# Two corner tables written from SBUF inside the preceding stages, instead of through a DRAM image after them

## The chip, the cores and the metric

The program runs on one core of a Trainium2 chip. The metric is the device time of one execution in microseconds, which is the time of that one core. Engines are TensorE (PE, its weight loads PEld), VectorE (DVE), ScalarE (ACT), GpSimd (POOL) and SyncE (SP), which here only starts DMAs and waits.

## The reference

The input `x` is (4, 64, 48, 48) in f32: four images, 64 channels, 48 x 48 cells. Four layers follow, each a mixer over the image and then a feed-forward part per cell, both with a layer norm ahead and a residual sum behind:

```python
x = x + L2_conv(ln_c(x), pw_w, off_w, off_b, dw_w)         # layer 2
t = to_tokens(x); t = t + L2_ffn(ln_t(t), gate_w, gate_b, W1, b1, W2, b2); x = from_tokens(t)
x = x + L3_conv(ln_c(x), w_off, b_off, w_dcn, b_dcn)       # layer 3
```

Layers 0 to 2 have the same feed-forward part, a mixture of eight experts (64 to 128 to 64 channels, GELU between), of which each cell takes its two likeliest. The mixer of layer 2 multiplies the normed cells by `pw_w` (64 x 64), and by `off_w` (18 x 64) plus `off_b` for 9 offsets in y and x a cell; it reads the product of `pw_w` at the 9 shifted places by bilinear interpolation, which needs four neighbouring cells each, and sums the nine with the depthwise weights `dw_w`. The mixer of layer 3 gets offsets and a mask from a 3 x 3 convolution of the normed cells, reads the normed cells at nine shifted places in the same way, and multiplies the result by `w_dcn` (a deformable convolution). Its feed-forward part works on the half of the cells that a router picks.

## The kernel before

The running sum `X` stays in SBUF as [128 partitions, 72 slots, 64 channels] f32. A partition is one block of 12 rows by 6 columns of an image (4 images, 4 blocks down, 8 across); a slot is one cell of the block, row by row. Feed-forward stages go through the 72 slots in nine chunks of eight slots.

A program is a row of stages, each with its own names (`l1f` is the feed-forward part of layer 1) and a barrier at its end. The stages that matter here, in order:

- `l1f`, the mixture of layer 1 (`mixture_ffn`). For each chunk: norm (DVE, with the inverse root by a power on POOL, line 711), transposes of the normed cells on PE into PSUM (`l1f_ps_turn`, line 890), gate and softmax, and for each of two halves and eight experts an "up" product of two passes (lines 924 and 925, into `l1f_ps_hidden`) and GELU on ACT; then for each slot a "down" product of eight matmuls (line 934, into `l1f_ps_expert`), scaled and summed by DVE (lines 806 and 829). PSUM has eight banks: four hold hidden values, two the transposes, two the experts' results. The ups of one half stand between the downs of the half before it, three experts to a slot. The order on each engine is the order of the code, and semaphores tie the engines.
- `l2a`: norm of all cells (`LayerNorm`), transposes, the product with `pw_w` and `off_w` side by side (`l2a_both`, 82 columns), and the result written to a DRAM image with a zero edge (`write_image`).
- `l2c` (`corner_points`): DVE works out index and four weights for 648 points a partition (9 for each slot). SP meanwhile loads each block with a one-cell rim back from the image (16 DMAs), ACT spreads it into rows of four neighbouring cells (1 KB a row), and SP writes these as the corner table in DRAM (line 1571, 64 DMAs).
- `l2f`: POOL reads table rows by indirect DMA, one DMA a point and 648 in all (line 1683), DVE weighs them, PE and DVE sum them; chunk by chunk the mixture of layer 2 runs behind, with a norm of its own.
- `l3a`: norm of all cells; on PE the convolution's weights (line 1953), transposes of the normed cells with a rim (`HaloSlots`, line 1051) and the 3 x 3 convolution for offsets and mask (line 1980, from what ACT copies at line 2005); beside it an image of the normed cells, its load with the rim and the second corner table, whose copies are shared between ACT and POOL. `l3c` is `corner_points` again. `l3g` gathers from the second table and multiplies by `w_dcn`.

The chunk loops of the mixture stages run as one loop on the device for the chunks in the middle and as written-out code at the ends.

## Time and profile before

| | us |
|---|---|
| median of 3 runs (lowest to highest) | 3961.67 (3956.61 to 3966.16) |
| the profiled execution | 3953.09 |
| its span in the trace | 3951.3 |
| mean granted TensorE clock, share of full | 0.752 |

Busy time of that span: PE 2420.4 us (61%), DVE 2337.0 us (59%), POOL 1690.9 us (43%), ACT 825.9 us (21%). In the trace the stages lie so:

| stage | from | to | us | PE busy | DVE busy | POOL busy | ACT busy |
|---|---|---|---|---|---|---|---|
| l1f | 1340.0 | 1603.6 | 263.6 | 245.5 | 216.7 | 17.5 | 125.7 |
| l2a | 1604.5 | 1674.0 | 69.5 | 41.0 | 32.5 | 13.1 | 14.5 |
| l2c | 1674.7 | 1818.3 | 143.6 | 0.0 | 24.6 | 0.0 | 16.4 |
| l2f | 1818.4 | 2728.3 | 909.9 | 627.0 | 546.4 | 636.6 | 132.9 |
| l3a | 2729.5 | 2930.0 | 200.5 | 127.4 | 38.7 | 27.4 | 36.4 |
| l3c | 2930.0 | 2963.0 | 33.0 | 0.0 | 26.2 | 0.1 | 2.2 |
| l3g | 2963.0 | 3830.0 | 867.0 | 400.6 | 545.9 | 642.4 | 108.6 |

Busy time is a mean over a stage and says nothing of which engine ends last in it. How to read the rows further down: a row of a timeline is one instruction (or several alike, "x4"), with its start, its length, its engine and source line, what it writes and reads, and in brackets how long its engine had been idle and what ended that; "SPq" is the queue of SP, where a row is the starting of a DMA and not its transfer.

### The profile page before, as it was taken

The numbers are of one execution on the slowest core, as the hardware profiler recorded it, in microseconds if no ns is written. First come the engines' busy times: TensorE is split into PE (matmuls) and PEld (weight loads), VectorE is DVE, ScalarE is ACT, GpSimd is POOL, SyncE is SP. The second block draws the span as 40 slices with busy tenths as digits, with TensorE's granted clock in tenths as the row PEclk, the third lists the DMA queues.
The fourth block names the chain that finished last, engine by engine and source line by source line (L and its number), as shares of the span: only waits on it lengthen the run. The fifth ranks groups of instructions, "written<-read, shape, count | busy, mean of one in ns | idle before, by whom it ended". The sixth has DMA issues, their size and how long they took to land. (4 is left out here: it accounts for less than half of the span.)

```text
span 3951.3 us, 38335 instructions
## 1 busy us (share of the span) xinstructions
PE 2420.4 (61%) x13640; PEld 1866.5 (47%) x13640; DVE 2337.0 (59%) x2861; ACT 825.9 (21%) x1310; POOL 1690.9 (43%) x1501
## 2 busy tenths in 40 slices
PE   3868996961777899602667777776642454444451
PEld 2768995960333689501244444445212443334341
DVE  5983886121999488522456666667025666666656
ACT  2242542011332255210011111112110111111110
POOL 2000002001888100104777777762007777777730
PEclk7986997985898899755778888887875555555555
DMA  1000000014000000144333333330433333333321
GB/s 27 1 1 10 0 0 10 1 29 48 0 0 0 9 0 0 33 86 105 105 94 103 102 102 102 102 93 7 80 75 114 102 102 102 102 101 100 102 64 25
DMA packets 95353, 221.30 MB, mean 56 GB/s; under 512 B 35212, under 2 KB 47140, under 8 KB 94485
## 3 DMA queue, kind: packets, MB, share of 16 engines
q0 software_dynamic: 62208, 169.95, 14.9%
q1 hardware_dynamic: 33045, 50.05, 6.8%
q8 instruction: 59, 0.97, 0.1%
q14 instruction: 41, 0.34, 0.0%
HBM read 190.95 MB, written 28.96 MB: 56 GB/s over the span
## 5 line engine op out<-in xcount | busy, mean ns | idle before, releaser
L1683 POOL DMA_INDIRECT l3g_rows<-l_table,l_index x648 | 627.3, 968 | 196.9 <-issue 195.3
L1683 POOL DMA_INDIRECT l2f_rows<-l_table,l_index x648 | 620.5, 958 | 197.3 <-issue 194.3
L1733 PE MATMUL l2f_ps_sampled<-l2f_rows,ident 128*128 128x512 f32 (+1 forms) x1152 | 376.8, 485 | 243.0 <-DVE l2f_rows L1701 178.4
L1349 POOL TENSOR_TENSOR l1w_point<-l1w_hat_x,l1w_hat_a 128x1296 f32<-128x1296 f32 x100 | 291.6, 2956 | 348.9 <-ACT l1w_hat_x L1310 234.5
L1733 PEld LDWEIGHTS l2f_ps_sampled<-l2f_rows,ident 128*128 128x128 f32 x1152 | 199.3, 209 | 419.0 <-DVE l2f_rows L1701 247.7
L1394 PE MATMUL l1w_ps_acc<-l1w_part,ident 128*128 128x384 f32 x600 | 236.4, 542 | 198.0 <-DVE l1w_part L1369 198.0
L1707 DVE TENSOR_REDUCE l3g_sampled<-l3g_rows 128x576 f32<-128x2304 f32 x72 | 293.3, 4074 | 2.5
L1394 PEld LDWEIGHTS l1w_ps_acc<-l1w_part,ident 128*128 128x128 f32 x600 | 118.2, 209 | 316.1 <-DVE l1w_part L1369 220.7
L1701 DVE TENSOR_TENSOR l2f_rows<-l2f_rows,l2f_ps_near_weight 128x2304 f32<-128x2304 f32 x72 | 183.5, 2548 | 110.2 <-DMA l2f_rows<-l_table,l_index 109.6
L2110 PE MATMUL l3g_ps_turn<-ident,l3g_sampled 128*128 128x128 f32 (+1 forms) x360 | 93.0, 422 | 234.7 <-DVE l3g_sampled L1707 234.7
L2118 PE MATMUL l3g_ps_out<-l_taps_w,l3g_sampled_t 128*128 128x64 f32 (+1 forms) x720 | 182.4, 424 | 61.2 <-ACT l3g_sampled_t L2156 61.2
L1701 DVE TENSOR_TENSOR l3g_rows<-l3g_rows,l3g_ps_near_weight 128x2304 f32<-128x2304 f32 x72 | 183.2, 2545 | 52.4 <-DMA l3g_rows<-l_table,l_index 52.0
L2118 PEld LDWEIGHTS l3g_ps_out<-l_taps_w,l3g_sampled_t 128*128 128x128 f32 (+1 forms) x720 | 160.8, 318 | 101.5 <-ACT l3g_sampled_t L2156 81.2
L984 ACT ACTIVATE l2f_hidden<-l2f_ps_hidden,l2f_b_t 128x512 f32<-128x512 f32 x144 | 93.3, 685 | 515.1 <-PE l2f_ps_hidden L925 515.0
L2110 PEld LDWEIGHTS l3g_ps_turn<-ident,l3g_sampled 128*128 128x128 f32 (+1 forms) x360 | 62.5, 207 | 245.9 <-DVE l3g_sampled L1707 163.6
L1369 DVE TENSOR_TENSOR l1w_part<-l1w_v_halo,l1w_ps_share 128x1152 f32<-128x1152 f32 x100 | 135.3, 1353 | 72.7 <-DMA l1w_v_halo<-v_image 68.9
L1380 DVE TENSOR_REDUCE l1w_ps_share<-l1w_point 128x144 f32<-128x1296 f32 x100 | 150.3, 1503 | 0.0
L934 PEld LDWEIGHTS l2f_ps_expert<-l2f_w,l2f_hidden 128*128 128x128 f32 x1152 | 142.0, 194 | 3.4
L934 PEld LDWEIGHTS l1f_ps_expert<-l1f_w,l1f_hidden 128*128 128x128 f32 x1152 | 140.5, 193 | 4.0
L2123 PE MATMUL l3g_ps_turn<-ident,l3g_parts 128*128 128x128 f32 x72 | 17.7, 428 | 202.9 <-DVE l3g_parts L2216 202.9
L934 PEld LDWEIGHTS l0f_ps_expert<-l0f_w,l0f_hidden 128*128 128x128 f32 x1152 | 140.0, 192 | 3.8
L934 PE MATMUL l2f_ps_expert<-l2f_w,l2f_hidden 128*128 128x64 f32 x1152 | 138.1, 274 | 0.0
(527 smaller groups left out, 5157.2 us busy)
## 6 DMA issues: line engine op xcount, KB each, us to landing
l2f_rows<-l_table,l_index POOLq DMA_INDIRECT x648
l3g_rows<-l_table,l_index POOLq DMA_INDIRECT x648
l_table<-l2c_table_rows SPq DMA_DIRECT2D x64, 144.0 KB
l_table<-l3a_table_rows SPq DMA_DIRECT2D x64, 144.0 KB
l1w_v_halo<-v_image SPq DMA_DIRECT2D x16, 320.0 KB
l2c_table_halo<-l_image SPq DMA_DIRECT2D x16, 182.0 KB
l3a_table_halo<-l_image SPq DMA_DIRECT2D x16, 182.0 KB
load_x_channels<-in_x SPq DMA_DIRECT2D x4, 576.0 KB
```

The lines of the kernel that those rows point to most:

```text
L934: mm = pe.matmul(ps_y[k % 2][:, e], hidden[:, e, k * P:(k + 1) * P], w2[:, e], start=False, stop=(e == E_N - 1))
L984: act.activation(hidden[:, e, half * BANK:(half + 1) * BANK], ps_h[e % NH_BUF][:], ACT.Gelu, bias=b1_t[:, e:e + 1])\
L1349: pool.tensor_tensor(point[n % 2][:], hat_x[e][:], hat_a[(q * N + d) % 2][:], ALU.mult).then_inc(s["point"], 1)
L1369: dve.tensor_tensor(part[n % 2][:].rearrange("p (i m c) -> p i m c", i=QR, c=HD), v_h[:, q * QR + d:(q + 1) * QR + d, e * HEADS:(e + BX) * ...
L1380: dve.tensor_reduce(share[:, n % 2 * QS * HEADS:(n % 2 + 1) * QS * HEADS], point[n % 2][:].rearrange("p s (h k) -> p (s h) k", k=K2), AX, ...
L1394: mm = pe.matmul(acc[:, i, 0:BX * C], ident[:], part[n % 2][:, i * BX * C:(i + 1) * BX * C], start=(m == 0), stop=(m == NSTEP - 1))
L1683: pool.indirect_dma_start(out=self.rows[s % NBUF][:, k], out_offset=None, in_=self.table, in_offset=bass.IndirectOffsetOnAxis(ap=self.inde ...
L1701: dve.tensor_tensor(rows, rows, w.unsqueeze(2).to_broadcast([P, K2 * CORNERS, C]), ALU.mult).then_inc(self.weighed, 1)
L1707: return dve.tensor_reduce(self.sampled[n % 2][:], self.rows[n][:].rearrange("p k (r c) -> p k c r", c=C), AX, ALU.add)\
L1733: mm = pe.matmul(out, self.ident[:], self.gather.rows[n][:, points, q * C:(q + 1) * C], start=(q == 0), stop=(q == CORNERS - 1))
L2110: mm = pe.transpose(ps_t[k % 2][0:cols.stop - cols.start, m * P:(m + 1) * P], v[:, cols], ident[:])
L2118: mm = pe.matmul(ps_o[k % 2][:, 0:C], vt[k % 2][rows, m], taps_w[rows, m], start=(m == 0), stop=(m == NPAIR - 1))
```

## The change

Three things change together.

First the corner table's layout. It is now ordered as SBUF is: a row of the table is 648 + 72 x partition + slot, 1 KB (four neighbouring cells), and 9864 rows with zeros ahead and behind. Each cell of SBUF is written to the four rows in which it is a neighbour, by SP straight from SBUF: six DMAs for each of the 12 rows of a block (`write_table_row`), two of 128 x 5 pieces of 512 B and four of 128 pieces of 256 B. So 1792 pieces and 786,432 B go out for each of 12 rows, 72 DMAs a table. Both images, their loads with the rim and the copies for the table are gone. The index of a point needs eight more DVE steps.

Second, layer 2's norm, its product and its table (`PointwiseNext`) move into the chunk loop of `l1f`, two chunks behind; the stage `l2a` is gone. PSUM there is now three banks for hidden values, one for transposes, two for experts and two for the new work. The ups stand two experts to a slot.

Third, layer 3's norm and table (`TableNext`) move into `l2f`; `l3a` keeps the weights, the transposes with the rim and the convolution. The chunk loops are written out in all three mixture stages.

```diff
+LEAD = (NX + 1) * S
+TABLE_ROWS = LEAD + P * S
+ROW_WRITES = 6
+def write_table_row(sp, table, x, i, sem):
+    at = lambda p, row, j, r, c: (LEAD + p * S + row * BX + j) * CORNERS * C + (2 * r + c) * C
+    own = x[:, i * BX:(i + 1) * BX]
+    for r, row, p in ((0, i, 0), (1, i - 1, 0) if i else (1, BY - 1, -NX)):
+        pairs = bass.AP(tensor=own.tensor, offset=own.offset, ap=[own.ap[0], [C, BX - 1], [1, 2 * C]])
+        put = lambda where, dims: bass.AP(tensor=table.tensor, offset=table.offset + where, ap=[[S * CORNERS * C, P]] + dims)
+        sp.dma_start(put(at(p, row, 0, r, 0), [[CORNERS * C, BX - 1], [1, 2 * C]]), pairs).then_inc(sem, 16)
+        sp.dma_start(put(at(p, row, BX - 1, r, 0), [[1, C]]), own[:, BX - 1]).then_inc(sem, 16)
+        sp.dma_start(put(at(p - 1, row, BX - 1, r, 1), [[1, C]]), own[:, 0]).then_inc(sem, 16)
...
+    def sync_start(self, sp):
+        sp.dma_start(self.pw[:], self.A["L2_conv_pw_w"]).then_inc(self.loaded, 16)
+        sp.dma_start(self.off_w[:], self.A["L2_conv_off_w"]).then_inc(self.loaded, 16)
+        sp.dma_start(self.dw_raw[:], self.A["L2_conv_dw_w"].rearrange("c y x -> c (y x)")).then_inc(self.dw_loaded, 16)
+        sp.wait_ge(self.zeroed, 1)
+        for t in self.tables:
+            for first in (0, TABLE_ROWS - LEAD):
+                rows = t[first:first + LEAD].rearrange("m n -> (m n)").rearrange("(p n) -> p n", p=P)
+                sp.dma_start(rows, self.zeros[:]).then_inc(self.cleared, 16)
+        sp.wait_ge(self.one, 4)
+        sp.dma_start(self.both[C:C + 1, C:], self.A["L2_conv_off_b"].unsqueeze(0)).then_inc(self.bias_loaded, 16)
...
+    def tensor_taps(self, pe):
...
+        pe.wait_ge(self.bias_loaded, 16)
...
+    def turn(self, pe, m):
+        pe.wait_ge(self.norm.ready, m // 2 + 1)
+        pe.wait_ge(self.copied, m) if m else pe.wait_ge(self.taps_ready, 1)
+        for k in range(self.HALF):
+            mm = pe.transpose(self.ps_t[0:C, k * P:(k + 1) * P], self.xn[:, m * self.HALF + k], self.ident[:])
+        mm.then_inc(self.turned, 1)
+
+    def project(self, pe, m):
+        pe.wait_ge(self.copied, m + 1)
+        if m:
+            pe.wait_ge(self.points, m)
+        for k in range(self.HALF):
+            mm = pe.matmul(self.ps_o[:, k], self.xt[m % 2][:, k], self.both[:], start=True, stop=True)
+        mm.then_inc(self.made, 1)
+
...
+    def sync(self, sp):
+        sp.wait_ge(self.cleared, 16 * 2 * len(self.tables))
+        for i in range(BY):
+            sp.wait_ge(self.points, -(-(i + 1) * BX // self.HALF))
+            write_table_row(sp, self.table, self.xp, i, self.written)
...
+class TableNext:
+    def __init__(self, st, X, xn, table, table_written, var, rstd):
+        self.xn, self.table, self.written = xn, table, table_written
+        self.norm = NormOfChunks(st, X, xn, var, rstd)
+
+    def sync(self, sp):
+        for i in range(BY):
+            sp.wait_ge(self.norm.ready, -(-(i + 1) * BX // CH))
+            write_table_row(sp, self.table, self.xn, i, self.written)
...
-        NH_BUF = 2 if sampling else 4
+        following = table_of(st, both_var[:, CH:], both_rstd[:, CH:]) if table_of else None
+        points = points_of(st, minus_half) if points_of else None
+        NH_BUF = 2 if sampling else 3 if points else 4
...
-        NT_BUF = 1 if sampling else 2
+        NT_BUF = 1 if sampling or points else 2
...
+            if points:
+                points.sync_start(sp)
+                points.sync(sp)
+            if following:
+                following.sync(sp)
...
+                if following:
+                    pool.tensor_tensor(both_rstd[:], both_var[:], minus_half[:], ALU.pow).then_inc(s["rstd"], 1)
+                else:
+                    pool.tensor_tensor(rstd, var, minus_half[:, 0:CH], ALU.pow).then_inc(s["rstd"], 1)
...
+                next_steps = points.vector(dve, i - 1) if points and i else ()
+                next_after = dict(zip((1, 4, 7), next_steps))
...
+            def follow(c):
+                following.norm.variance(dve, c).then_inc(s["var"], 1)
+                dve.wait_ge(s["rstd"], c + 3)
+                following.norm.scale(dve, c)
...
+                if following and i:
+                    dve.wait_ge(s["added"], 2 * i)
+                    following.norm.centre(dve, i - 1)
                 if sampling and not last_chunk:
                     norm(i + NORM_AHEAD, False)
+                elif following:
+                    follow(i - 1)
...
+            for i in range(NCH):
+                chunk(i, i < sampled_chunks, i == NCH - 1)
+            dve.wait_ge(s["added"], 2 * NCH)
+            if following:
+                following.norm.centre(dve, NCH - 1)
+                follow(NCH - 1)
+            if points:
+                for step in points.vector(dve, NCH - 1):
+                    step()
...
-            HIDDEN_AT = (range(0, 3), range(3, 6), range(6, 8), ())
+            HIDDEN_AT = (range(0, 2), range(2, 4), range(4, 6), range(6, 8)) if points else (range(0, 3), range(3, 6), range(6, 8), ())
             LOGITS_AT = {3: range(0, 2), 4: range(2, 4), 5: range(4, 6), 6: range(6, 8)}
 
             def chunk(i, sample, last_chunk=False):
 
                 for k in range(CH):
-                    down(i, k)
                     half = 1 - k // SLOTS
-                    if last_chunk and not half:
-                        continue
-                    for e in HIDDEN_AT[k % SLOTS]:
-                        up(i if half else i + 1, half, e)
+                    if not points:
+                        down(i, k)
+                    if half or not last_chunk:
+                        for e in HIDDEN_AT[k % SLOTS]:
+                            up(i if half else i + 1, half, e)
+                    if points:
+                        down(i, k)
+                        if i >= 2 and k in (0, 3):
+                            points.turn(pe, 2 * (i - 2) + k // 3)
+                        if i >= 2 and k in (2, 5):
+                            points.project(pe, 2 * (i - 2) + k // 3)
...
+                for m in range(2 * (NCH - 2), 2 * NCH):
+                    points.turn(pe, m)
+                    points.project(pe, m)
...
+            sp.wait_ge(table_written, 16 * ROW_WRITES * BY)
...
+            flat = base_y
+            link(dve.scalar_tensor_tensor(out=flat[:], in0=corner[0][:], scalar=float(BX), in1=corner[1][:], op0=ALU.mult, op1=ALU.add))
+            for a, (cells, jump) in enumerate(((BY, NX * S - BY * BX), (BX, S - BX))):
+                c = corner[a][:]
+                link(dve.tensor_scalar(whole[:], c, 1.0 / cells, None, ALU.mult))
+                link(dve.scalar_tensor_tensor(out=over[:], in0=whole[:], scalar=float(cells), in1=c, op0=ALU.mult, op1=ALU.is_gt))
+                link(dve.tensor_tensor(over[:], whole[:], over[:], ALU.subtract))
+                link(dve.scalar_tensor_tensor(out=flat[:], in0=over[:], scalar=float(jump), in1=flat[:], op0=ALU.mult, op1=ALU.add))
+            link(dve.tensor_scalar(index[:], flat[:], image_base[:, 0:1], None, ALU.add))
...
+        written = keep.sem("table_written")
+        table = nc.dram_tensor("l2_table", (TABLE_ROWS, CORNERS * C), F32).ap()
+        with Stage(nc, "l2x") as x:
+            off = x.sb("offsets", [P, S, 2 * K2])
+            xp = x.sb("xp", [P, S, C])
+            mixture_ffn(nc, "l1f", X, ident, rev_rank, A, 1,
+                        points_of=lambda st, minus_half: PointwiseNext(st, X, xp, off, dw, (table, table3), written, ident, minus_half, A))
+            corner_points(nc, "l2c", off, False, weight, index, A, written)
+
+        mixture_ffn(nc, "l2f", X, ident, rev_rank, A, 2, lambda st: DepthwiseSampling(st, X, table, index, weight, dw, ident),
+                    table_of=lambda st, var, rstd: TableNext(st, X, xn3, table3, written3, var, rstd))
...
-            xn = st.sb("xn", [P, S, C])
-            ln = LayerNorm(st, X, xn, 1e-6)
...
-                sp.wait_ge(ln.ready, NLN)
-                write_image(sp, image, xn, s["image"])
-                sp.wait_ge(s["edge"], 16 * 2 * B)
-                sp.wait_ge(s["image"], 16 * B * NY)
-                corner_table.sync(sp)
...
-                    if n % TABLE_EVERY == TABLE_EVERY - 1 and n // TABLE_EVERY < corner_table.pieces:
-                        corner_table.scalar(act, n // TABLE_EVERY)
...
+        with Stage(nc, "late") as late:
+            xn3 = late.sb("xn3", [P, S, C])
+            written3 = late.sem("table_written")
+            table3 = nc.dram_tensor("l3_table", (TABLE_ROWS, CORNERS * C), F32).ap()
+            mixture_and_deformable_depthwise(nc, X, xn3, table3, written3, ident, rev_rank, A)
+            deformable_conv_and_selective_ffn(nc, X, xn3, table3, written3, ident, A)
```

On PE, inside a chunk of `l1f`, one slot with its ups before (`l1f_ps_expert` down, `l1f_ps_hidden` up):

```order
L932 MATMUL l1f_ps_expert<-l1f_b_parts,l1f_two_rows 128x512
L934 MATMUL l1f_ps_expert<-l1f_w,l1f_hidden 128x64 x8
L920 ISA
L922 REGISTER_ALU
L924 MATMUL l1f_ps_hidden<-l1f_xt,l1f_w_high 128x512
L925 MATMUL l1f_ps_hidden<-l1f_xt,l1f_w_low 128x512
L922 REGISTER_ALU
L924 MATMUL l1f_ps_hidden<-l1f_xt,l1f_w_high 128x512
L925 MATMUL l1f_ps_hidden<-l1f_xt,l1f_w_low 128x512
```

and the same place of a later chunk of the changed kernel (`l1f_ps_next_turn` and `l1f_ps_next_out` are layer 2's transposes and products):

```order
L1193 MATMUL l1f_ps_expert<-l1f_b_parts,l1f_two_rows 128x512
L1195 MATMUL l1f_ps_expert<-l1f_w,l1f_hidden 128x64 x8
L802 MATMUL l1f_ps_next_out<-l1f_next_both,l1f_next_xt 128x82 x4
L1149 MATMUL l1f_ps_turn<-ident,l1f_parts 128x128 x4
L1185 MATMUL l1f_ps_hidden<-l1f_xt,l1f_w_high 128x512
L1186 MATMUL l1f_ps_hidden<-l1f_xt,l1f_w_low 128x512
L1185 MATMUL l1f_ps_hidden<-l1f_xt,l1f_w_high 128x512
L1186 MATMUL l1f_ps_hidden<-l1f_xt,l1f_w_low 128x512
L1193 MATMUL l1f_ps_expert<-l1f_b_parts,l1f_two_rows 128x512
L1195 MATMUL l1f_ps_expert<-l1f_w,l1f_hidden 128x64 x8
L794 MATMUL l1f_ps_next_turn<-ident,l1f_next_xn 64x128 x4
```

Layer 2's products now stand between the downs of one slot and the ups ahead of the next, and the transposes of the stage's own norm are split in two fours.

On SP, at the start of `l1f` in the changed kernel (`l_table` the corner tables, `l2x_xp` the product with `pw_w`):

```order
L910 DMA l1f_b<-in_L_ffn_b 1x512 x2
L719 DMA l1f_next_pw<-in_L_conv_pw_w 64x64
L720 DMA l1f_next_off_w<-in_L_conv_off_w 18x64
L721 DMA l1f_next_dw_raw<-in_L_conv_dw_w 64x9
L726 DMA l_table<-l1f_next_zeros 128x1296 x4
L728 DMA l1f_next_both<-in_L_conv_off_b 1x18
L645 DMA l_table<-l2x_xp 128x5x128
L646 DMA l_table<-l2x_xp 128x64
L647 DMA l_table<-l2x_xp 128x64
```

The bias `off_b` is loaded behind the four DMAs that fill the tables' ends with zeros, and the table's rows behind that; the loads of `l2c`'s base stand behind all 72.

On DVE, behind the softmax of the last chunk of `l2f` in the changed kernel (before, line 806's scaling followed the weights at once):

```order
L1038 TENSOR_TENSOR l2f_weight<-l2f_first,l2f_prob 128x64
L670 TENSOR_REDUCE l2f_next_total<-X 128x8
L671 TENSOR_SCALAR l2f_next_total<-l2f_next_total 128x8
L672 TENSOR_TENSOR late_xn<-X,l2f_next_total 128x512
L682 TENSOR_REDUCE l2f_var<-l2f_next_square 128x8
L684 TENSOR_SCALAR l2f_var<-l2f_var 128x8
L688 TENSOR_TENSOR late_xn<-late_xn,l2f_rstd 128x512
L1044 TENSOR_TENSOR l2f_scaled<-l2f_ps_expert,l2f_weight 128x512
```

Layer 3's norm of the chunk before stands between the weights and the first scaling.

## Rows read from the trace of the kernel before

**Rows 1.** Timeline 1602 to 1818: start us, us, engine line op out<-in, count, [idle before<-releaser].
```profile
1602.93 0.69 DVE L829 TENSOR_TENSOR X<-X,l1f_mixed 128x512 f32<-128x512 f32 x1
...
1674.73 0.36 SPq L1614 DMA_DIRECT2D l2c_base_y<-in_base_y  x1
1679.84 0.83 DVE L1635 TENSOR_TENSOR l2c_pos<-l_offsets,l2c_base_y 128x648 f32<-128x648 f32 x1 [15.92 <-DMA l2c_image_base<-in_image_base]
1681.24 0.50 DVE L1638 TENSOR_SCALAR l2c_whole<-l2c_pos 128x648 int32<-128x648 f32 x1
...
1698.77 0.83 DVE L1650 SCALAR_TENSOR_TENSOR l2c_over<-l2c_corner 128x648 f32<-128x648 f32 x1
1700.22 5.32 DVE L1658 TENSOR_TENSOR l_weight<-l2c_near 128x648 f32<-128x648 f32 x4
...
1722.98 90.65 SPq L1571 DMA_DIRECT2D l_table<-l2c_table_rows  x64
1818.35 0.10 POOL L701 MEMSET l2f_minus_half<- 128x8 f32 x1 [187.91 <-POOLq L52]
```

**Rows 2.** Timeline 2735 to 2931, stages l3a and l3c.
```profile
2735.69 1.46 PE L1953 MATMUL l3a_ps_w<-ident,l3a_dcn_w 64*64 64x64 f32 x18
2752.95 0.69 PE L1051 MATMUL l3a_ps_halo_turn<-ident,l3a_xn 128*64 128x128 f32 x2 [15.80 <-DVE l3a_xn L124]
2837.82 0.52 PE L1980 MATMUL l3a_ps_offsets<-ident,l3a_offset_channels 27*128 27x27 f32 x3 [23.71 <-ACT l3a_offset_channels L2005]
2913.49 0.66 DVE L2016 TENSOR_TENSOR l_offsets<-l3a_ps_offsets,l3a_off_b 128x486 f32<-128x486 f32 x1 [21.36 <-PE l3a_ps_offsets L1980]
2930.21 0.36 SPq L1614 DMA_DIRECT2D l3c_base_y<-in_base_y  x1
```

**Rows 3.** Windows, one chunk of l1f: us, PE, PEld, DVE, ACT, POOL busy, clock, DMA, GB/s.
```profile
1449.00:1477.00 28.00, 27.36 (x200) 25.24 (x200) 23.79 (x49) 13.81 (x21) 1.64 (x1) 1.00 0.00 0
```

**Rows 4.** Lines of the mixture stages: busy us, mean ns of one, idle before and its releasers.
```profile
L1683 POOL DMA_INDIRECT l2f_rows<-l_table,l_index x648 | 620.5, 958 | 197.3 <-issue 194.3 <-PE l2f_ps_sampled L1733 2.1 <-POOLq L1676 0.9
L711 POOL TENSOR_TENSOR l1f_rstd<-l1f_var,l1f_minus_half 128x8 f32<-128x8 f32 x10 | 16.4, 1637 | 214.6 <-DVEq L754 214.6
L140 POOL TENSOR_TENSOR l2a_ln_rstd<-l2a_ln_var,l2a_ln_power 128x18 f32<-128x18 f32 x4 | 12.8, 3220 | 12.9 <-DVE l2a_ln_var L119 12.9
L746 DVE TENSOR_TENSOR l1f_xn<-X,l1f_total 128x512 f32<-128x512 f32 x10 | 6.9, 692 | 0.3
L924 PE MATMUL l2f_ps_hidden<-l2f_xt,l2f_w_high 128*128 128x512 f32 x144 | 67.3, 468 | 12.2 <-ACT l2f_hidden L984 12.1
L924 PE MATMUL l1f_ps_hidden<-l1f_xt,l1f_w_high 128*128 128x512 f32 x144 | 63.1, 438 | 0.0
```

**Rows 5.** Timeline, single rows of l1f and l2a.
```profile
1344.24 0.72 SPq L697 DMA_DIRECT2D l1f_b<-in_L_ffn_b  x2
1353.89 0.78 PE L924 MATMUL l1f_ps_hidden<-l1f_xt,l1f_w_high 128*128 128x512 f32 x1
1370.02 1.04 PE L890 MATMUL l1f_ps_turn<-ident,l1f_parts 128*128 128x128 f32 x8
1642.44 1.56 PE L1829 MATMUL l2a_ps_out<-l2a_both,l2a_xt 64*128 64x82 f32 x12
```

**Rows 6.** Windows with DMA alone: the weight loads of l1f, the table writes of l2c.
```profile
1341.00:1349.00 8.00, 1.78 (x8) 1.75 (x9) 5.84 (x11) 0.11 (x1) 1.84 (x2) 0.50 0.54 102
1723.00:1745.00 22.00, 0.00 (x0) 0.00 (x0) 0.00 (x0) 3.92 (x2) 0.00 (x0) 0.50 0.47 97
```

**Rows 7.** Page, DMA queues: packets, MB, share of 16 engines.
```profile
q1 hardware_dynamic: 33045, 50.05, 6.8%
```

**Rows 8.** Timeline, POOL at the last norm of l2f.
```profile
2676.53 1.67 POOL L711 TENSOR_TENSOR l2f_rstd<-l2f_var,l2f_minus_half 128x8 f32<-128x8 f32 x1 [19.57 <-DVEq L754]
```

**Rows 9.** Waits of l1f, 1366 to 1604: total us, times, longest.
```profile
DVE l1f_scaled L806 <- PE l1f_ps_expert L934: 20.0, 23, 1.8
```

More of the change, by code:

```diff
@@ L850, in _ @@
             if sampling:
-                with dve.Fori(0, AHEAD) as c:
+                for c in range(AHEAD):
                     for k in range(CH):
@@ L1870, in deformable_depthwise_and_mixture @@
-        corner_points(nc, "l2c", off, False, weight, index, A, lambda st: CornerTable(st, image, table, 4))
-        mixture_ffn(nc, "l2f", X, ident, rev_rank, A, 2, lambda st: DepthwiseSampling(st, X, table, index, weight, dw, ident))
+        written = keep.sem("table_written")
[6 more added lines that the diff above has]
+            corner_points(nc, "l2c", off, False, weight, index, A, written)
```

437 lines of the change are left out of this document (211 added, 226 removed).

## The prediction

> **What bounds the kernel now.** I read the busy shares first, and they settle nothing: PE 61%, DVE 59%, POOL 43% of the span are means over stages with different limits. So I went to the timeline at the stage borders. Between the last sum of layer 1 (1602.93 + 0.69 = 1603.62) and the first instruction of layer 2's gather (1818.35) lie 214.7 us [rows 1]. POOL waits 187.91 us there, and the single row that fills the second half is SP's 64 table writes, 90.65 us long, with no compute beside them but ACT's copies: that stretch is bounded by the way to the table (image, rim, copies, writes). The reader is to see that DVE's own index work is short: 1679.84 to 1705.54 (1700.22 + 5.32).
>
> The same look at layer 3's start shows PE idle 15.80 us until the normed cells are there, idle 23.71 us in the middle for an ACT row that had been held by table copies, and 14.15 us from DVE's last offsets (2913.49 + 0.66 = 2914.15, by which the convolution is over) to the next stage at 2930.21 [rows 2].
>
> The stages into which the work goes have their own limits. In a chunk of `l1f` PE is busy 27.36 of 28 us and DVE 23.79 [rows 3]: PE is the bound, and every PE microsecond added there counts. In `l2f` it is POOL: 648 gather DMAs with 620.5 us of busy and 194.3 us of issue, 1.26 us a DMA [rows 4]; what POOL is given besides counts, what PE and DVE get does not, as long as gathers are left to issue.
>
> **The change part by part.**
>
> *A. Out: l2a and l2c's table, 1603.62 to 1818.35, 214.7 us.* What is left is `corner_points` alone: 1.0 for the stage change (estimate), 5.1 from the issue of the base loads to the first DVE step (1674.73 to 1679.84), 25.7 of DVE, and eight new index steps. One axis has one such step as the 0.50 us cast and three as the 0.83 us row [rows 1], so 2 x (0.50 + 3 x 0.83) = 6.0, with gaps 6.3; and 1.3 for the end (estimate). Sum 39.4, gain 175.3. A new thing: the base loads stand behind the last 12 of the 72 table DMAs in SP's program, and the rest of their packets may lie ahead of them: bounds 0 to +20, I take +3. **A = −172.**
>
> *B. In: l1f carries layer 2's norm, transposes and products.* PE for each chunk: 8 transposes at 1.04/8 = 0.13 us, and 8 products as two passes each at 1.56/12 = 0.13 us a pass [rows 5]: 1.04 + 2.08 = 3.1. DVE: four passes over 128 x 512 at 692 ns [rows 4] and two short steps, also about 3.1, so 26.9 of a chunk that is now about 31: PE stays the bound. Seven chunks carry it in the loop, so +22. Unrolled loops: 0, since PE had no gap in the chunk to win back.
> The start: PE's depthwise taps wait for the bias, which SP issues behind four zero fills of 663,552 B, 2.65 MB. Two windows in which DMAs alone were busy give 102 GB/s at 0.54 of the engines and 97 at 0.47 [rows 6], so 189 to 206 GB/s at full share, 13 to 14 us. The fills can start behind the last weight loads (1344.24 + 0.72, and three more issues: about 1346.5) and end about 1360, the bias about 1362.5 with its own latency, where the first up product stood at 1353.89 [rows 5]: +9, bounds +4 (the order in the queues doesn't hold it back) to +22 (half the rate).
> The tail: the last two chunks' transposes and products come after the loop. Norm of the last chunk about 5 (three DVE passes, ACT, a POOL power of 1.64, DVE again, [rows 4]), then four half chunks of some 3.2 each (0.5 transposes, 0.6 copy, 1.0 products, two copies), of which the first lie beside the norm: +17, bounds 10 to 25. Three banks in place of four for hidden values I cost at 0 because the ups are spread two to a slot; the price if that cover is gone is a rival. **B = +48.**
>
> *The writes' rate* is what the trace doesn't show. A table row is 786,432 B in 1792 pieces. By bytes at 189 to 206 GB/s: 3.8 to 4.2 us [rows 6]. By pieces: q1's 33,045 packets took 6.8% of 16 engines' span, 0.068 x 16 x 3951 / 33,045 = 130 ns each [rows 7], and 112 pieces an engine give 14.6 us. I take 5, nearer the windows, in which the same queue wrote a table. Rows come ready every six slots of eight, about 23 us, so either end is hidden, and only the last rows show (in A).
> The Trainium skill (DMA: Bandwidth & Descriptors, "Specifications") states that pieces under 512 B are read, modified and written; 512 of the 1792 pieces are of 256 B. No row here shows such writes alone; by a doubled price for those alone the piece count would be 2304, and 14.6 us would become 18.7, still under 23.
>
> *C. In: l2f carries layer 3's norm.* POOL takes the two norms' roots in one power of 16 columns. Eight columns are 1.637 us and 18 are 3.220 [rows 4], so 0.158 a column and 2.9 for 16: +1.26 for each of 8 roots, +10 as POOL is the bound. At the end no gathers are left as cover: POOL had already waited 19.57 us at the last norm [rows 8]. There DVE's 3.1, a power and ACT's square stand in line between the weights and the scaling: +4.4 (DVE's 3.1 and 1.26) before the seventh, +7.2 in the eighth, +7.5 behind the ninth chunk. **C = +29**, bounds 15 to 45. DVE's work in the other chunks costs nothing beside the gather.
>
> *D. Out: layer 3's norm and table.* PE's rim transposes can follow the weights at 2735.69 + 1.46 = 2737.15 and not 2752.95: −15.8, with less waiting among the next ones −18 (bounds 14 to 24). ACT's table copies go, and with them the 23.71. The stretch of 14.15 to 2930.21 becomes a stage change of about 1: from 2914.15, that is −15.1 with what the table's landing held at the end [rows 2]. −1.5 for units that ran beside it, +6.3 for the index steps. **D = −52.**
>
> Sum: −172 + 48 + 29 − 52 = −147. From the profiled execution, 3953.1: 3806. The median of the runs lies 8.6 above that execution; a median of the changed kernel should too: **3815**. With the bounds of the parts added the likeliest case spans 3790 to 3840.
>
> **Rivals.**
> 1. *l1f stalls on its buffers.* Three hidden banks, one transpose bank and a chain PE, ACT, PE for layer 2's two turns in each chunk: whoever waits for a late copy holds the downs behind it. For it: in `l2f`, with two banks, the same up product waited 12.1 us for ACT's GELU, with four in `l1f` 0.0 [rows 4]; DVE's scaling already waits 20.0 us for PE and PE's downs for it [rows 9]. Against: ACT has 14 of 28 us free [rows 3], and a product stands two slots behind its transposes. At 4 to 6 us a chunk over seven chunks, +35: 3850.
> 2. *Small writes are slow but hidden.* At 14.6 us a row [rows 7] the zero fill and the bias also come late (+15), the base loads stand behind two rows (+15 rather than 3), and layer 3's last row is still under way at its `corner_points`: +30, 3845.
> 3. *Slower than before.* SP's twelve rows run end to end from the first ready row, at about 1454 in this trace's time: 1353.89 [rows 5], half a chunk of ups, 2.7 chunks of 28 us [rows 3] and 12 us that the change adds by then. The table wait then sets layer 2's start. The gain is gone when 12 rows last the 240 us from there to the new end of `corner_points` (1603.6 + 48 + 42 = about 1694) and another 147: 387 / 12 = 32.2 us a row, 288 ns a piece on each engine, over twice the 130 of [rows 7]. Were the pieces to cost 300 ns each, 33.6 us a row, the table wait would be 17 us longer than the gain and the time about 3979. It decides from 32.2 us on.
> 4. *More gain.* The bias isn't held back (+4), the tails lie beside other work (B's 10, C's 15), D's upper end: 3780.
> The change does what it says on every engine's order, so a rival in which nothing moves has no weight of mine.
> The Trainium skill (DMA: Bandwidth & Descriptors, "Queues, rings and completion order") states that a ring's descriptors are taken in order; by it the bias lies behind the zeros in full and +9 stands, without it +4. The row shows only the issue's order.
>
> **How the numbers follow.** Forecast 0.62 (3790 to 3840), rival 1 0.13 (3840 to 3875), rival 2 0.12 (3835 to 3870), rival 3 0.04 (3960 and more), rival 4 0.09 (3770 to 3790). Range 3775 to 3870: outside lie rival 3, a third of rival 1 and half of rival 4, some 0.13, and a few hundredths for parts I mis-sized. 0.2%, 8 us, is about what a measurement of this kernel can tell from no change. Only rival 3 ends slower: 0.04; within 0.2% 0.01; faster 0.95.
>
> **What would show it.** A: DVE's first position step within 10 us of the last instruction of `l1f`, POOL's gather some 40 us after it. B: PE busy over 30 of a 31-us chunk; the first up product 4 to 22 us later against the stage's start; 10 to 25 us from the last sum of layer 1 to the stage's end. Table rows: SP's rows end before the next is ready, DMA share in `l1f` well under half. C: POOL's power at 2.9 us, its gathers 10 us longer in sum. D: no PE idle over 10 us in `l3a`. Wrong would make it: DVE or ACT, not PE, ending a chunk's waits in `l1f` by more than 4 us; a wait for the table at the end of `corner_points`; DVE's new work holding the gather back in `l2f`, which I cost at nothing.

## The result, and the profile after

| | before | changed |
|---|---|---|
| median of 4 runs (lowest to highest), us | 3962.89 (3956.61 to 3966.16) | 3821.53 (3820.32 to 3825.84) |
| ratio to before (95% interval) | | 0.9647 (0.9630 to 0.9664) |
| the profiled execution, us | 3953.09 | 3825.84 |
| its span, us | 3951.3 | 3823.9 |

The medians lie 141.4 us apart, where 147 was forecast, and 3821.5 is 6.5 us over the forecast of 3815, inside the range and inside the likeliest case's own range. The two profiled executions lie only 127 us apart: the one of before was a quick one, that of the changed kernel the slowest of its four. The stages below are compared between these two.

The first rows are of the changed kernel's timeline, around the end of `l1f` and `corner_points`. They answer [rows 1].

```profile
1627.99 0.68 DVE L1071 TENSOR_TENSOR X<-X,l1f_mixed 128x512 f32<-128x512 f32 x1
...
1635.57 0.63 ACT L678 ACTIVATE l1f_next_square<-l1f_next_xn 128x512 f32<-128x512 f32 x1
1636.23 0.69 DVE L682 TENSOR_REDUCE l1f_next_var<-l1f_next_square 128x8 f32<-128x512 f32 x1 [5.83 <-ACT l1f_next_square L678]
...
1643.92 0.37 SPq L645 DMA_DIRECT2D l_table<-l2x_xp  x1
...
1650.07 0.54 SPq L647 DMA_DIRECT2D l_table<-l2x_xp  x1
1651.74 0.33 SPq L1847 DMA_DIRECT2D l2c_base_y<-in_base_y  x1
1655.94 0.83 DVE L1864 TENSOR_TENSOR l2c_pos<-l2x_offsets,l2c_base_y 128x648 f32<-128x648 f32 x1 [16.38 <-DMA l2c_image_base<-in_image_base]
...
1682.62 5.33 DVE L1894 TENSOR_TENSOR l_weight<-l2c_near 128x648 f32<-128x648 f32 x4
...
1688.84 0.12 POOL L919 MEMSET l2f_minus_half<- 128x16 f32 x1 [50.00 <-POOLq L52]
```

The 90.65 us of table writes with no work beside them are gone, and 60 us lie between layer 1's last sum and the gather's stage where 214.7 lay. Two things in this stretch were not in the forecast. ACT's square of the last norm (1635.57) comes 5.2 us after DVE had centred the cells, because it stands in ACT's order behind the copies of two half chunks. And the twelve DMAs of the last two rows keep SP until 1650.61, so that the stage can't end with the last points at about 1647.5.

The loop of `l1f`, in a window as in [rows 3], and the start of `l2f`'s tail, where PE sat idle (timeline of PE alone):

```profile
1460.00:1490.00 30.00, 29.58 (x223) 27.41 (x222) 26.15 (x53) 16.86 (x30) 3.27 (x2) 1.00 0.10 27
```

```profile
2565.35 0.79 PE L1185 MATMUL l2f_ps_hidden<-l2f_xt,l2f_w_high 128*128 128x512 f32 x1 [6.91 <-ACT l2f_hidden L1254]
...
2605.05 0.79 PE L1185 MATMUL l2f_ps_hidden<-l2f_xt,l2f_w_high 128*128 128x512 f32 x1 [7.88 <-ACT l2f_hidden L1254]
```

PE fills a chunk as before, 29.58 of 30 us; waits of this length for ACT in `l2f` are new. Here is what surrounds that second wait, from the timeline:

```profile
2596.01 0.69 DVE L1071 TENSOR_TENSOR X<-X,l2f_mixed 128x512 f32<-128x512 f32 x1
...
2602.37 0.63 ACT L678 ACTIVATE l2f_next_square<-late_xn 128x512 f32<-128x512 f32 x1 [8.18 <-DVE late_xn L672]
...
2604.01 2.89 POOL L934 TENSOR_TENSOR l2f_rstd<-l2f_var,l2f_minus_half 128x16 f32<-128x16 f32 x1 [34.19 <-DVE l2f_var L684]
2604.31 1.26 ACT L1254 ACTIVATE l2f_hidden<-l2f_ps_hidden,l2f_b_t 128x512 f32<-128x512 f32 x2
...
2639.42 0.69 DVE L1071 TENSOR_TENSOR X<-X,l2f_mixed 128x512 f32<-128x512 f32 x1
...
2647.08 0.37 SPq L645 DMA_DIRECT2D l_table<-late_xn  x1
...
2656.89 0.30 SPq L2044 DMA_DIRECT2D l3a_off_w<-in_L_conv_w_off  x1
```

ACT's square waited 8.18 us for DVE, and the GELU that PE needs stands behind it. From the sum of the eighth chunk (2596.01) to that of the ninth (2639.42) it takes 43.4 us. The same two sums of the kernel before:

```profile
2706.57 0.69 DVE L829 TENSOR_TENSOR X<-X,l2f_mixed 128x512 f32<-128x512 f32 x1
2727.59 0.69 DVE L829 TENSOR_TENSOR X<-X,l2f_mixed 128x512 f32<-128x512 f32 x1
```

21.0 us. Windows of the last chunk show why, first of the changed kernel, then of the one before (us, PE, PEld, DVE, ACT and POOL busy, granted clock, DMA share, GB/s):

```profile
2616.00:2636.00 20.00, 20.00 (x87) 19.13 (x86) 8.62 (x10) 1.37 (x2) 0.00 (x0) 0.50 0.00 1
```

```profile
2692.00:2712.00 20.00, 18.79 (x128) 16.07 (x127) 12.22 (x29) 10.63 (x16) 0.00 (x0) 1.00 0.00 1
```

The changed kernel's PE does less in more time: it works without a gap and at a granted clock of 0.50 (1.2 GHz), where it had 1.00 (2.4 GHz).

The stages of the two profiled executions, each from the first DMA of a stage to that of the next:

| part | forecast | measured | from |
|---|---|---|---|
| A, the table of layer 2 | −172 | −177 | 214.7 to 37.1 and 1 for the stage change |
| B, start of l1f | +9 | +8.1 | first up 22.0 us after the first DMA, 13.9 before |
| B, loop | +22 | +13.3 | first up to last sum 263.0, 249.7 before |
| B, tail | +17 | +22.1 | last sum to 1651.74, less 1 |
| C, gather of l2f | +10 | +18.0 | first to last gather 854.5, 836.5 before |
| C, tail of l2f | +19 | +39 | last gather to l3a 111.4, 72.5 before |
| D, l3a and l3c | −52 | −56 | 233.3 to 177.0 |
| all of these | −147 | −133 | |

`l1f` began 3.6 us later, and what follows `l3c` took 1.6 us more: −127 in all.

### The profile page after: what moved, and what is told of

Same layout as the page of the kernel before. It is cut to its first block and busy times, and to the rows that moved or that the text cites. A ratio compares the mean times of both kernels' runs of the same rounds, so it can differ in the third digit from the quotient of the medians.

```text
span 3823.9 us, 35587 instructions
## 1 busy us (share of the span) xinstructions
PE 2433.0 (64%) x13568; PEld 1876.8 (49%) x13568; DVE 2333.5 (61%) x2895; ACT 807.8 (21%) x1347; POOL 1692.2 (44%) x1499
## 3 DMA queue, kind: packets, MB, share of 16 engines
q1 hardware_dynamic: 66695, 41.81, 5.1%
## 5 line engine op out<-in xcount | busy, mean ns | idle before, releaser
L1195 PEld LDWEIGHTS l2f_ps_expert<-l2f_w,l2f_hidden 128*128 128x128 f32 x1152 | 153.7, 208 | 3.8
L1195 PE MATMUL l2f_ps_expert<-l2f_w,l2f_hidden 128*128 128x64 f32 x1152 | 149.2, 287 | 0.0
```

Source lines behind the costliest of these rows:

```text
L1195: mm = pe.matmul(ps_y[k % 2][:, e], hidden[:, e, k * P:(k + 1) * P], w2[:, e], start=False, stop=(e == E_N - 1))
```

## The experiments

Theory: the gain is the direct writing of the tables; what the carried work costs in `l1f` is PE time and serial ends; in `l2f` it costs more than it saves, by ACT's order and the clock. Rival for the whole: the overlap itself is what pays. The rivals for single steps stand with each run.

**1. Layer 3's norm back in l3a.**

```diff
-        mixture_ffn(nc, "l2f", ..., table_of=lambda st, var, rstd: TableNext(...))
+        mixture_ffn(nc, "l2f", ...)
...
 # l3a
+            ln = LayerNorm(st, X, xn, 1e-6)
...
+                for i in range(BY):
+                    sp.wait_ge(ln.ready, ln.slots_ready((i + 1) * BX))
+                    write_table_row(sp, table, xn, i, written)
```

> The changed kernel with layer 3's norm taken out of l2f and put back at the head of l3a as one norm of all cells; the table rows are still written straight from SBUF, now during l3a. In the trace of the changed kernel l2f is 968.1 us long against 911.1 before, and l3a 138.2 against 200.7. Theory (carrying the norm in l2f costs as much as it saves, and what gained in l3a is the direct writing): l2f returns to about 911 (-57), l3a grows by the norm's 16 to 20 us to about 156, the table writes are hidden beside the convolution; about -38 us, a time near 3784. Rival (the overlap itself is what pays, and rows written during l3a hold up its transposes or the points behind it): l3a returns to 180 or more, and the time is 3810 to 3830.

Measured: 3789.61 us (3787.13 to 3791.94), ratio 0.9589 (0.9559 to 0.9619). `l2f` takes 915.4 us, `l3a` 158.2. A window of `l3a` while the rows go out:

```profile
2626.00:2663.00 37.00, 25.61 (x107) 13.30 (x105) 11.75 (x28) 10.85 (x26) 3.47 (x2) 0.75 0.87 229
```

Twelve rows go out in 41 us (first start 2622.26, last 2662.66), 3.4 us a row at 229 GB/s, beside the transposes and the convolution. SP's 72 starts are 37.5 of these 41 us: the pace is near SP's own and says little of what the transfers alone could do. So the norm in `l2f` cost 52.7 us and saved 20.1: the theory holds, the rival falls.

**2. The squares of `l2f`'s tail on DVE.**

```diff
...
+        if own:      # the last three chunks
...
+            dve.tensor_tensor(self.square[:], out, out, ALU.mult).then_inc(self.squared, 1)
```

> The changed kernel, but in l2f the squares of layer 3's norm are worked out by DVE and not by ACT for the last three of the nine chunks. In the trace of the changed kernel PE is idle 7.88 us before the last chunk's second half because ACT's GELU stands behind ACT's square, which waits for DVE; from there on the granted clock is 0.50 until the stage's end, and from the sum of the eighth chunk to the sum of the ninth it takes 43.4 us where 21.0 were before. Theory (ACT's order idles PE and the clock falls with it): PE's pause before the last ups shrinks under 3 us, the clock stays at 1.00, and that stretch takes 27 to 31 us: l2f is 12 to 17 us shorter, the time 3805 to 3810. Rival (DVE's serial norm is the wait, whoever takes the square): PE still pauses 6 us or more, the clock still falls, and the time moves by under 5 us.

Measured: 3814.95 us (3809.54 to 3815.21), ratio 0.9650 (0.9620 to 0.9680). `l2f` is 957.8 us, 10.3 shorter. From sum to sum the last chunk takes 30.5 us, as the theory had it, but PE still pauses, now for DVE (timeline of PE):

```profile
2611.36 0.80 PE L1198 MATMUL l2f_ps_expert<-l2f_b_parts,l2f_two_rows 128*128 128x512 f32 x1 [6.13 <-DVE l2f_scaled L1049]
```

The clock falls to 0.50 here too, at about 2608, but is back at 1.00 by 2620. So each theory has a part, and the time lies between the two forecasts: DVE's serial norm stops PE whoever takes the square. The pause itself shrank by only 1.8 us, so I put most of the 12.9 us won down to the clock's earlier return; experiment 3 tests that.

**3. That norm behind the ninth chunk.** No pause ahead of the last eight slots:

```diff
-                elif following:
+                elif following and not last_chunk:
                     follow(i - 1)
...
 # behind the loop
+                for c in (NCH - 2, NCH - 1):
+                    following.norm.centre(dve, c)
+                    follow(c)
```

> The changed kernel, but in l2f layer 3's norm of the eighth chunk stands behind the ninth chunk's sums, beside that of the ninth, and not between its weights and its first scaling. So PE has no pause ahead of the last eight slots. Theory (the pause ahead of them lets the granted clock fall to 0.50, and the last slots on a slow PE are most of what the tail costs beyond the forecast): the clock stays at 1.00 in the last chunk, from the eighth chunk's sum to the ninth's takes 21 to 23 us (43.4 in the changed kernel), and behind it two norms and four rows of the table stand open, 24 to 28 us where 17.5 were: l2f is 10 to 15 us shorter, the time 3806 to 3812. Rival (the clock falls there whatever is ahead, or the two norms take it all back): the last chunk still takes over 35, or the time moves by under 4 us.

Measured: 3806.53 us (3800.23 to 3811.16), ratio 0.9626 (0.9602 to 0.9650); `l2f` 951.9 us, 16.2 shorter. The last chunk, in a window of the same length:

```profile
2582.00:2602.00 20.00, 19.38 (x145) 17.63 (x144) 16.88 (x33) 6.67 (x10) 0.00 (x0) 1.00 0.00 1
```

145 matmul records of PE in 20 us where the changed kernel had 87. From sum to sum 21.0 us (2584.05 to 2605.06), behind it 24.3. With the pause gone the clock stays and the chunk is as long as before the change: theory held.

**4. The taps at the end of the first chunk, and 5. the bias ahead of the zero fills.**

```diff
...
-            if points:
-                points.tensor_taps(pe)
             for e in range(E_N):
                 up(0, 0, e)
             for i in range(NCH):
                 chunk(i, i < sampled_chunks, i == NCH - 1)
+                if points and i == 0:
+                    points.tensor_taps(pe)
```

> The changed kernel, but PE's products for the depthwise taps, with the wait for the bias behind them, stand at the end of l1f's first chunk and not before its first up product. Theory (the start is late by the taps' 4.3 us on a slow PE and by the weights' turns, and not by the bias): the first up product comes 4 to 4.5 us earlier against the stage's start (22.0 us after the first DMA issue in the changed kernel, 13.3 before), so about 17.6, and the stage is 2 to 4 us shorter. Rival, as I had forecast it (the first up product waits for the bias behind the zero fills): with that wait out of the way it comes at 13 to 14, 8 to 9 us earlier.

```diff
+        sp.dma_start(self.both[C:C + 1, C:], self.A["L2_conv_off_b"].unsqueeze(0)).then_inc(self.bias_loaded, 16)
         sp.wait_ge(self.zeroed, 1)
         for t in self.tables:
```

> The changed kernel, but the bias is loaded ahead of the four zero fills. Theory (the bias isn't what the start waits for): the first up product stays 21 to 23 us behind the stage's first DMA issue. Rival, the term of my forecast (bias behind the fills, +9): it comes 5 to 9 us earlier, at 13 to 17.

Measured on the timelines, first the kernel before (its first up product stands in [rows 5]), then the changed kernel, then the taps late, then the bias first (one run each, 3821.66 and 3822.16 us):

```profile
1339.99 1.17 SPq L689 DMA_DIRECT2D l1f_gate_w<-in_L_ffn_gate_w  x2
```

```profile
1343.62 1.17 SPq L902 DMA_DIRECT2D l1f_gate_w<-in_L_ffn_gate_w  x2
...
1352.39 0.47 PE L741 MATMUL l1f_ps_next_turn<-ident,l1f_next_pw 64*64 64x64 f32 x2 [10.19 <-DMA l1f_next_off_w<-in_L_conv_off_w]
...
1361.60 3.67 PE L763 MATMUL l1f_ps_next_turn<-l1f_next_spread,l1f_next_ones 64*128 64x64 f32 x16
...
1365.62 0.79 PE L1185 MATMUL l1f_ps_hidden<-l1f_xt,l1f_w_high 128*128 128x512 f32 x1
```

```profile
1340.11 1.17 SPq L902 DMA_DIRECT2D l1f_gate_w<-in_L_ffn_gate_w  x2
...
1357.97 0.77 PE L1185 MATMUL l1f_ps_hidden<-l1f_xt,l1f_w_high 128*128 128x512 f32 x1
```

```profile
1343.47 1.17 SPq L902 DMA_DIRECT2D l1f_gate_w<-in_L_ffn_gate_w  x2
...
1365.22 0.79 PE L1185 MATMUL l1f_ps_hidden<-l1f_xt,l1f_w_high 128*128 128x512 f32 x1
```

13.9 us before, then 22.0, 17.9 and 21.8. (The 13.3 of the expectation counts from the second of the two starts in that first row.) Loading the bias first changes nothing; taking the taps away brings 4.1 us, of which 2.2 are left at the stage's end (305.9 us to `l2c`'s first DMA, 308.1). The start did not wait for the bias, and windows of the changed kernel show why:

```profile
1353.00:1357.00 4.00, 2.94 (x14) 2.29 (x13) 3.83 (x7) 1.06 (x4) 0.00 (x0) 0.50 1.02 415
1361.00:1365.00 4.00, 4.00 (x20) 3.98 (x20) 2.80 (x7) 0.26 (x1) 0.00 (x0) 0.50 0.00 0
```

The zero fills went out at 415 GB/s, twice the 189 to 206 of the forecast, and from 1361 to 1365 no DMA was busy: the bias, which SP had started at 1354.13, and the fills had landed before the taps began at 1361.60. The whole times can't tell 2 us.

**6. Rows in pieces of 256 B alone.**

```diff
-        sp.dma_start(put(at(p, row, 0, r, 0), [[CORNERS * C, BX - 1], [1, 2 * C]]), pairs).then_inc(sem, 16)
-        sp.dma_start(put(at(p, row, BX - 1, r, 0), [[1, C]]), own[:, BX - 1]).then_inc(sem, 16)
+        sp.dma_start(put(at(p, row, 0, r, 0), [[CORNERS * C, BX], [1, C]]), own).then_inc(sem, 16)
+        sp.dma_start(put(at(p, row, 0, r, 1), [[CORNERS * C, BX - 1], [1, C]]), own[:, 1:BX]).then_inc(sem, 16)
```

> The changed kernel with every table row written in pieces of 256 B alone, still in six DMAs: 3072 pieces a row in place of 1280 of 512 B and 512 of 256 B, the same 786,432 B. In the trace of the changed kernel the last two rows of layer 3's table went out at 247 GB/s. Theory (bytes set the price, and it is hidden either way): the time moves by under 6 us, at 3816 to 3828, and a table's last rows still go out at over 200 GB/s. Rival (the price goes by the piece, as in my upper bound, or small pieces cost double): the same rows go out at 140 GB/s or less, about 11 to 14 us for the last two, and as they stand open at the end of l2f the time grows by 4 to 8 us.

Measured: 3830.59 us, one run. The last two rows' windows, the changed kernel and this one:

```profile
2648.00:2652.00 4.00, 0.00 (x0) 0.00 (x0) 0.00 (x0) 0.00 (x0) 0.00 (x0) 0.50 0.91 246
```

```profile
2652.00:2656.00 4.00, 0.00 (x0) 0.00 (x0) 0.00 (x0) 0.00 (x0) 0.00 (x0) 0.50 1.04 215
```

By full share 246 / 0.91 = 270 GB/s against 215 / 1.04 = 207: small pieces cost 30% more. The end of `l2f` from the last scaling to `l3a`'s first DMA is 9.8 us in both: SP's twelve starts take 6.5 and 6.9 us of it, the stage change the rest, and no wait for the rows stands there. The time is 9 us higher where under 6 was expected; `l1f` is 2.2 and `l2f` 3.8 longer, the rest lies where nothing was changed, in one run. So the rate is nearer to bytes than to pieces; the size of the time's rise is not settled.
The Trainium skill (DMA: Bandwidth & Descriptors, "Specifications") states that pieces under 512 B are read, modified and written. If that doubled their price, 1792 units of the mixed row would become 3072 and 270 GB/s would become 158 (an estimate from that rule and the trace). 207 lies between that and no price at all, so a doubling does not show here; that small pieces are dearer would also follow from any fixed price for a piece, and this run can't tell the two apart.

**7. Layer 0 with layer 1's banks and order.**

```diff
...
-        NH_BUF = 2 if sampling else 3 if points else 4
+        NH_BUF = 2 if sampling else 3 if layer == 0 else 3 if points else 4
```

with the single transpose bank and the two ups ahead of each down for layer 0 as well.

> The changed kernel, but layer 0's mixture gets what layer 1's has: three banks for hidden values, one for transposes, and two up products to a slot ahead of its down; nothing is added to its work, so that its length shows the price of the banks alone. From its first DMA issue to its last sum it is 255.5 us in the changed kernel (four banks, written-out loop) and 260.9 in the kernel before. Theory (the banks cost nothing): 252 to 259. Rival 1 of the forecast (4 to 6 us a chunk): 280 or more.

Measured: from 360.35 to 619.80, 259.4 us: 4.0 more than with four banks, half a microsecond a chunk. Just over what I gave for "nothing", an order of magnitude under rival 1. The chain for layer 2's turns, the other half of that rival, is not in this run. (The whole run, 3828.82 us, can't show it.)

**8. Nothing carried, tables written directly.**

```diff
-            mixture_ffn(nc, "l1f", ..., points_of=lambda st, minus_half: PointwiseNext(...))
+            mixture_ffn(nc, "l1f", X, ident, rev_rank, A, 1)
+            with Stage(nc, "l2a") as st:      # as before, without the image
...
+                for i in range(BY):
+                    sp.wait_ge(s["off"], i + 1)
+                    write_table_row(sp, table, xp, i, written)
```

> Both tables written straight from SBUF in the new layout, but nothing carried in the stages before: layer 2's norm and products in a stage l2a of their own as in the kernel before (its rows go out as they are made, one row for each unit of six slots), layer 3's norm in l3a. From the first DMA of l1f to that of l2c it takes 308.1 us in the changed kernel; here l1f without its extra work should take about 258 (263.05 before, less the 5 that the written-out loop gave layer 0) and l2a some 67 (69.5 before, with an image's last half to land): 326. Theory (the direct writing is nearly the whole gain, and the overlap with l1f is worth some 17 us): 3789.6 + 17 = about 3807, or 146 to 154 us below the kernel before. Rival (the overlap is what pays): 3840 or more.

Measured: 3806.70 us (3801.73 to 3808.72), ratio 0.9620 (0.9596 to 0.9645). `l1f` takes 256.0 us to its last sum (263.6 before, so the written-out loop is worth 7.6; the 263.05 of the expectation again counts from the second start), `l1f` and `l2a` together 327.4 to `l2c`'s first DMA, against 308.1 with layer 2's work carried. The direct writing with the written-out loops is worth 149 us by itself, more than the whole change. The loops of layers 0 and 1 are 5.4 and 7.6 of that, so some 136 are left for the direct writing (an estimate, as the loop of `l2f` was not measured alone).

**9 and 10. What pays, together.** Experiments 1 and 4, ACT's last square of `l1f` one half chunk earlier, and the last two rows started in `l2c` behind the base loads:

```diff
 # ACT, l1f
                 points.norm.squares(act, NCH - 1)
+                points.copy_turned(act, m + 3)
...
 # corner_points, SP
+            if late:
+                for i in range(BY - LATE_ROWS, BY):
+                    write_table_row(sp, late[0], late[1], i, table_written)
```

> The kernel with layer 3's norm back in l3a, and three edits of l1f with it: the taps at the end of its first chunk, ACT's last square one half chunk earlier, and the last two of the twelve table rows issued by SP in l2c behind the base loads and not at the end of l1f. Theory (each removes a wait of its own on the path): taps -2.2, ACT's order -3.4, the rows' issue -3.2 from the 3789.6 us of the norm's move alone: 3779 to 3783. Rival (what follows takes up the gain, or the two rows land too late for the gather): 3787 to 3792, with a wait for the table at the end of l2c.

Measured: 3779.85 us (3776.53 to 3783.12), ratio 0.9551 (0.9528 to 0.9573). From layer 1's last sum to the first position step 19.8 us (27.3 in the changed kernel), and no wait for the table. As expected.

```diff
...
+        for step, n in ((centre, 0), (centre, 1), (variance, 0), (variance, 1), (centre, 2), (scale, 0), ...):
+            step(n)
```

> The same, and in l3a DVE's norm goes piece by piece (first and second of four pieces through to their scaling ahead of the rest), with ACT's squares ahead of its weight copies. Theory (PE's rim transposes wait for the first piece's scaling, 20.6 us after l3a's first DMA issue): they start 7 to 8 us earlier and the time is 5 to 8 us below the kernel without this edit, 3772 to 3777. Rival (the transposes then wait for later pieces or for ACT's copies instead): under 2 us.

Measured: 3780.07 us (3778.78 to 3784.95), the same. PE's waits in the first 70 us of `l3a`, without this edit and with it (waiting, released by: total us, times, longest):

```profile
PE l3a_ps_halo_turn L1354 <- DVE late_xn L124: 13.1, 1, 13.1
...
PE l3a_ps_halo_turn L1354 <- DVE l3a_halo_slots L1397: 5.3, 4, 4.2
```

```profile
PE l3a_ps_halo_turn L1379 <- DVE l3a_halo_slots L1422: 8.7, 4, 7.6
PE l3a_ps_halo_turn L1379 <- DVE late_xn L145: 7.4, 1, 7.4
...
PE l3a_ps_halo_turn L1379 <- ACT l3a_halo_slots L1396: 2.0, 1, 2.0
```

The first wait shrinks by 5.7 us, and 5.4 come back as waits for DVE's and ACT's copies of the rim: the rival held.

## Why the prediction was right, and where it was wrong

**The sum.** The time was within 6.5 us, and much of that is luck. Misses of both signs offset one another: C was too small by 28 us, A, B and D each 4 to 5 us too pessimistic, so the parts miss by 14. And the forecast for the profiled execution, 3806, was 20 us under the measured 3825.84; the medians came closer because I added 8.6 us for a median above its profiled execution, and the changed kernel's median lay 4.3 us below it.

**A held.** `corner_points` starts 4.2 us after its base loads, and DVE's 32.0 us are the 25.7 and 6.3 of the forecast. The +3 for the queue behind the rows did not come: the base loads landed at once.

**B's start had nearly the right size and the wrong cause.** +8.1 against +9, but experiment 5 shows that the bias was there in time: the step that failed is the price of the fills, 13 to 14 us by the rate of [rows 6], where the windows shown there have them at twice that rate and all DMA over by 1361. The term should have been PE's: the taps 4.1 us (experiment 4); of the rest the timeline shows 1.5 us for the load of `off_w`, behind which PE begins 8.8 us after the first DMA (7.2 before), and 1.5 for the weights' turns (1352.39 to 1353.90). I counted the DMAs that the step moves and not its instructions on PE. The Trainium skill (DMA: Bandwidth & Descriptors, "Queues, rings and completion order") states that a ring's descriptors are taken in order; that bore on a wait that PE never had, and no run here shows whether the bias kept its place behind the zeros.

**B's loop was sized right for PE and wrong for the loop.** These are sums of two chunks that follow one another, in experiment 8 without layer 2's work and in the changed kernel with it:

```profile
1441.50 0.69 DVE L1071 TENSOR_TENSOR X<-X,l1f_mixed 128x512 f32<-128x512 f32 x1
1467.95 0.69 DVE L1071 TENSOR_TENSOR X<-X,l1f_mixed 128x512 f32<-128x512 f32 x1
```

```profile
1487.14 0.68 DVE L1071 TENSOR_TENSOR X<-X,l1f_mixed 128x512 f32<-128x512 f32 x1
1516.68 0.68 DVE L1071 TENSOR_TENSOR X<-X,l1f_mixed 128x512 f32<-128x512 f32 x1
```

26.45 and 29.54 us: 3.1 more, as counted, the price of the banks included, and PE is the bound with 29.58 busy of 30 us. I put the writing-out of the loop at 0 because PE showed no gap; it gave 5.4 us in layer 0 and 7.6 in layer 1 (experiment 8). What in the loop took that time, no run shows.

**B's tail** was 22.1 against 17, inside the bounds: ACT's order and SP's starts, which I had not counted. Experiment 9 takes both out, and from the last sum to the first position step it is 7.5 us shorter.

**C failed by size, beyond its bound of 45.** The gather's term was right in what it named: POOL's power is 2.935 us where I had 2.9, and eight of them took 23.5 us against 13.4. Not named were longer gathers and longer waits for PE. These are the lines of the gather in the changed kernel, as in [rows 4]:

```profile
L1919 POOL DMA_INDIRECT l2f_rows<-l_table,l_index x648 | 625.0, 964 | 200.6 <-issue 192.8 <-PE l2f_ps_sampled L1969 6.9 <-POOLq L1912 0.9
L934 POOL TENSOR_TENSOR l2f_rstd<-l2f_var,l2f_minus_half 128x16 f32<-128x16 f32 x8 | 23.5, 2935 | 6.4 <-DVEq L990 6.2
```

Busy +4.5 us, of which 2.2 go when experiment 1 takes the norm and the writes out (622.8), and waits for PE +4.8, of which 2.7 go there (4.2 left). So the new work did hold the gather back, which I had costed at nothing, by no more than these few microseconds. Experiment 1's `l2f` is still 4.3 us longer than that of the kernel before; the norm is 52.7 of C's 57. The tail's term was the worse one: +7.2 for the last chunk where it was 22.4. I had added DVE's serial instructions and not asked what PE would do meanwhile: it pauses 7.88 us, and its clock is low for the rest of the stage. Experiment 3 shows that without the pause the chunk takes its old 21.0 us. And behind the ninth chunk 15.6 us where I had 7.5: the norm is 6.9, and SP's twelve starts and the stage change are 9.8. The starts I had not counted.

**D held** (−56 against −52). The rim transposes began at 2664.34, 7.5 us into the stage; the waits of 15.80 and 23.71 us of [rows 2] are gone, PE's longest wait behind its weights is 6.3 us. The stretch that I gave as 14.15 us is 16.06 (2914.15 to 2930.21); the sum's 15.1 was worked out from the right one. But C's 57 us eat D whole: experiment 1 shows that what gains in `l3a` is the direct writing, and that the norm did not need to move.

**The writes** cost 3.4 us a row (experiment 1), under the lower bound of 3.8 and far from 14.6, at a pace near that of SP's starts. The packets of [rows 7], 130 ns each, were no measure for them: in the changed kernel the same queue's 66,695 packets take 5.1%, 47 ns each, with fewer bytes in each.

**The rivals.** Rival 1: the banks cost 4.0 us a stage and not 35 (experiment 7), and from 1376 to 1628 in the changed `l1f` this is PE's only wait for another engine (total us, times, longest):

```profile
PE l1f_ps_expert L1193 <- DVE l1f_scaled L1044: 3.5, 8, 0.5
```

Rivals 2 and 3 fall with the rate. Rival 4's time came only with layer 3's norm taken out of `l2f` again (experiments 1 and 9), so not by its own terms.

The kernel before had a pause in this tail too, for DVE's norm:

```profile
2680.25 1.09 PE L890 MATMUL l2f_ps_turn<-ident,l2f_parts 128*128 128x128 f32 x4 [5.50 <-DVE l2f_parts L764]
```

Its clock fell to 0.50 there and was back at 1.00 by 2691. What stays open is why the clock came back within about 10 us behind the pauses of 5.50 us (kernel before), 6.91 us (changed kernel) and 6.13 us (experiment 2), and not at all in that stage behind the one of 7.88 us, although PE worked 20.00 of 20 us there.

## What to carry to other kernels

Work that is moved into a stage is free only as long as that stage's own cover lasts: at its end, where the gather or the products run out, each moved instruction stands in line, on ACT and SP too. Measure the part of a change that removes a detour (here DRAM, halo and copies) apart from the part that overlaps: here the first, with the written-out loops, gave 149 us, carrying layer 2's work some 17 more, and carrying layer 3's norm gave 32 back. A pause of PE ahead of its last products is priced at the clock that it may cost and not at its own length alone. And a number that comes out right proves no term: the start of `l1f` was 8.1 us late where 9 was forecast, for another reason.

## What the runs showed of the hardware

With PE busy without a gap from 2616 to 2636 the granted clock stayed at 0.50 (1.2 GHz) after a pause of 7.88 us, and the last chunk took 43.4 us; without a pause it was 1.00 (2.4 GHz) and 21.0. Table rows from SBUF went to DRAM at 229 GB/s over 37 us while PE, ACT and DVE worked, and pieces of 256 B in place of mostly 512 B lowered the rate at full share from 270 to 207 GB/s, less than in proportion to their number. Zeros in pieces of 5184 B (a partition's 1296 values) went out at 415 GB/s with a DMA share of 1.02.
